# The down projection's weights issued behind the third unit's operand rows

## The chip, the cores and the metric

One Trainium2 chip, all 8 cores. Each core takes an eighth of the batch and runs the same program; the cores do not talk to each other. The metric is the device time in microseconds of the slowest core. The kernel before took 226.16 us, the median of three runs (225.56 to 226.20).

## What is computed

Two layers, each a cross attention and a feed-forward part, every part behind a layer norm and added to x (64 batches of 64 x 256). The reference, cut:

```python
x = x + attention_L0(layernorm(x), ctx, ctx, gamma)          # 8 heads of 8 rows, softmax over 256 keys
x = x + experts_L0(layernorm(x), gate_w, bias,               # 16 routed experts, top 4, and a shared one
                   w_gate, w_up, w_down, sw_gate, sw_up, sw_down)
x = x + attention_L1(layernorm(x), ctx, ctx, Wq, Wk, Wv, Wo)
x = x + ffn_L1(layernorm(x), w1, w2, w3)                     # weights rounded to -1, 0, 1; hidden size 704

# experts_L0, for each of the 17 experts
acc = acc + cw[:, None] * (silu(x @ wg.T) * (x @ wu.T) @ wd.T)
```

`wg` and `wu` of all experts are the kernel's `w_gu`, `wd` of all experts is its `w_d`, `w1` and `w2` are `w12`.

## The kernel before, in words

A core has 8 batches and treats them in four units of two batches, so that a unit has 128 rows. Each unit goes through stages: the operand rows of the first attention (A, N, O, P), its score maxima (H, M), its exponentials (X) and values (V), its quotient (G, F), the router (R), nine expert groups (E, Y, T, Z), the second attention (C) and the last block (D). The units overlap: while unit 0 is in its experts, unit 1 is in its first attention, and so on.

The order of the work is written out by hand. `ORDER` holds one list for each engine; an item such as `2A3` is unit 2, stage A, step 3. Each engine's program runs down its list, with semaphores in front of what has to wait. The list of SP (the sync engine) is a list of DMA issues. SP has one DMA queue, ACT has a second one. Nothing decides the order at run time: an issue that has to wait holds everything behind it in its list.

The steps that matter here:

- `0L0` to `0L8` (`load_weights`, L476): the nine groups of the gate and up weights, 512 KB each (the first 256 KB), into four staging slots in `late_1`. From `0L4` on an issue waits until POOL has split the group that had the slot before.
- `0L9` (L478): `wd`, all 17 experts' down weights, one DMA of 2176 KB. It has its own buffer and no wait. Its one reader is the down projection, stage Z on PE (`down`, L1307), which waits for it before its first matmul (`0Z0`).
- `0L10` (L481): the last block's first two weight matrices, `w12`, 1408 KB, into the staging slots; it waits until POOL has split all nine groups. `0L11` (L484, L486): `w3`, 640 and 64 KB.
- `uA2`, `uA3` (L442, L446, `send_rows`): unit u's split rows, written to a scratch tensor `rows` in HBM. `uP0` (L457, `fetch_rows`): unit u's operand rows read back from it into `aug`, 4 DMAs of 192 KB. For unit 1 both stand in ACT's list (`1P0`, `1P1`, `1P2`), for units 2 and 3 in SP's. The third unit is unit 2.
- `uM0` (L464, `send_maxima`): unit u's transposed maxima, two DMAs of 16 KB into `aug`. The exponentials' scores on PE (`1X0`, L1214) wait for them.
- On ACT, `0Q0` (L696, L698) takes the absolute sums of w1 and w2 as soon as `w12` is there, `0Q1` (L702) that of w3. `0E0` and `0E1` (L682) are the tanh of the first two expert groups, and `1X0`, `1X1` (L645) the first exponentials of unit 1. Their order in ACT's list:

```python
... 0R2 0R3 0Q0 0E0 0Q1 0E1 1X0 1X1 0T0 0T1 1X2 1X3 ...
```

- On PE, `0E0 0E1 1X0 0T0 0W22 0W23 0S0 0T1 1X2` is the corresponding stretch: two expert groups (L1287), unit 1's first scores (L1214), the transposes of the hidden values (L1295), the sum over the weights' absolute values (`0S0`, L1149), the second scores.

Of the kernel before, what the change touches and what calls it, by code (L numbers as in the profile page):

```python
# [32 lines left out]
class Chain:  # L33
# [14 lines left out]
RING = True  # L48
ORDER = {
    "SP": """  # L50
    0N0 0N1 1N1 2N0 0L2 1N0 0L0 0L1 0I1 0L3 2N1 0L9 0L4 3N0 0L6 0L5 0L7 0L8 2A2 2A3 0I0 3N1 2P0 0L10 0L11 1M0
    3A2 2M0 3A3 1G0 3P0 2G0 3M0 3G0 0D25 1D25 2D25 3D25
    """,
    "POOL": """
    0I0 0A0 0I1 0I2 1A0 0I3 2A0 0U0 0U1 0U2 0U3 0U4 0U5 0U6 0U7 0U8 3A0 0R0 0C0 1R0 2R0 0D2 1C0 0D17 3R0 2C0 1D2
# [1419 lines left out]
```

## Time and profile before

| | us |
|---|---|
| median of 3 runs | 226.16 (225.56 to 226.20) |
| the profiled execution, device time | 224.6 |
| its span, slowest core (core 0) | 222.6 |
| spans of all cores | 219.6 to 222.6 |
| PE busy | 193.4 (87%) |
| DVE busy | 164.4 (74%) |
| ACT busy | 111.4 (50%) |
| POOL busy | 38.4 (17%) |
| DMA: moved by core 0 | 16.46 MB, 74 GB/s over the span |

The profile shows the slowest core, core 0, unless a core is named. The span runs from the first to the last instruction; the device time of the same execution is 2.0 us more. All times in the rows are microseconds from the span's start. Engines: PE matmul, PEld its weight loads, DVE, ACT, POOL, SP; a name with a q (SPq, ACTq) is the engine's own sequencer, which issues DMAs.

### The profile page before, as it was taken

The numbers are of one execution on the slowest core, as the hardware profiler recorded it, in microseconds if no ns is written. First come the engines' busy times: TensorE is split into PE (matmuls) and PEld (weight loads), VectorE is DVE, ScalarE is ACT, GpSimd is POOL, SyncE is SP. The second block draws the span as 40 slices with busy tenths as digits, with TensorE's granted clock in tenths as the row PEclk, the third lists the DMA queues.
The fourth block names the chain that finished last, engine by engine and source line by source line (L and its number), as shares of the span: only waits on it lengthen the run. The fifth ranks groups of instructions, "written<-read, shape, count | busy, mean of one in ns | idle before, by whom it ended". The sixth has DMA issues, their size and how long they took to land.

```text
span 222.6 us, 3967 instructions; the slowest of 8 cores (219.6 to 222.6 us)
## 1 busy us (share of the span) xinstructions
PE 193.4 (87%) x1384; PEld 138.6 (62%) x1384; DVE 164.4 (74%) x450; ACT 111.4 (50%) x232; POOL 38.4 (17%) x43
## 2 busy tenths in 40 slices
PE   1768699966899999979989999999999999977784
PEld 0645574454657765646767777666867777854562
DVE  4896940299884996487899996624788779999873
ACT  3556458731778138666652345845542433533341
POOL 7428744580000000020000100000000010110100
PEclk9965555699679999999999999999999999999999
DMA  6999999568500002250100000001000000000001
GB/s 116 253 286 324 271 245 201 162 141 264 178 27 0 0 0 82 58 133 8 42 0 1 0 9 0 1 3 30 18 3 0 1 0 4 0 0 24 0 27 47
DMA packets 10139, 16.46 MB, mean 74 GB/s; under 512 B 2024, under 2 KB 7560, under 8 KB 9864
## 3 DMA queue, kind: packets, MB, share of 16 engines
q1 hardware_dynamic: 8856, 14.64, 23.8%
q10 hardware_dynamic: 1264, 1.57, 3.1%
q8 instruction: 11, 0.18, 0.4%
q14 instruction: 8, 0.07, 0.1%
HBM read 12.44 MB, written 2.88 MB: 69 GB/s over the span
## 4 chain that ended last, share of the span: by engine, by line
PE 50%; DVE 27%; issue 5%; DMA 5%; SPq 5%; ACT 5%; POOL 1%; ACTq 0%; DVEq 0%
PE GU L1287 15%; DVE mneg L862 9%; PE Y L1307 8%; PE OD L1238 6%; SPq L524 4%; DVE taken L894 3%; PE S L1214 3%; PE GU L1295 2%; DMA proj<-in_w_proj 2%; PE GU L1319 2%; DVE work L955 2%; DMA taken<-od_sb 2%; PE OD L1136 2%; PE S L1391 2%; ACT kmask L725 1%
## 5 line engine op out<-in xcount | busy, mean ns | idle before, releaser
L1287 PE MATMUL GU<-wgu_h,yT_split 128*128 128x512 f32 (+1 forms) x144 | 53.2, 418 | 0.3
L1307 PE MATMUL Y<-wd,work 128*128 128x256 f32 x136 | 35.1, 385 | 0.1
L862 DVE TENSOR_REDUCE mneg<-S 128x4 f32<-128x1024 f32 x27 | 32.1, 1219 | 2.4 <-PE S L1184 2.3
L1287 PEld LDWEIGHTS GU<-wgu_h,yT_split 128*128 128x128 f32 x144 | 27.6, 196 | 9.7 <-issue 2.4
L645 ACT ACTIVATE E<-S 128x1024 f32<-128x1024 f32 x30 | 29.7, 1026 | 7.5 <-PE S L1214 5.3
L1287 PE MATMUL GU<-wgu_l,yT_split 128*128 128x512 f32 (+1 forms) x72 | 28.3, 393 | 0.0
L1307 PEld LDWEIGHTS Y<-wd,work 128*128 128x128 f32 x136 | 23.9, 191 | 4.1 <-issue 0.8
L682 ACT ACTIVATE work<-GU 128x256 f32<-128x256 f32 (+1 forms) x36 | 13.4, 373 | 24.2 <-PE GU L1287 24.2
L939 DVE SCALAR_TENSOR_TENSOR work<-work,GU 128x256 f32<-128x256 f32 (+1 forms) x36 | 14.5, 402 | 12.6 <-ACT work L682 12.5
L691 ACT COPY work<-GU 128x256 f32<-128x256 f32 (+1 forms) x36 | 12.9, 362 | 21.1 <-PE GU L1295 20.7
L569 POOL TENSOR_TENSOR wgu_l<-late,wgu_h 128x1024 fp32r<-128x1024 f32 (+1 forms) x9 | 19.9, 2238 | 10.4 <-ACT wgu_h L605 10.4
L955 DVE SCALAR_TENSOR_TENSOR work<-work,cw,GU 128x128 f32<-128x128 f32 x64 | 19.3, 344 | 0.9
L1238 PE MATMUL OD<-E,vpad 128*32 128x256 f32 x256 | 19.6, 434 | 0.0
L560 POOL TENSOR_TENSOR c_rstd<-c_ve,mhalf 128x1 f32<-128x1 f32 x4 | 2.2, 547 | 78.1 <-DVE c_ve L830 78.1
L1287 PEld LDWEIGHTS GU<-wgu_l,yT_split 128*128 128x128 f32 x72 | 14.2, 198 | 1.7
L1295 PE MATMUL GU<-ident,work 128*128 128x128 f32 x68 | 14.0, 286 | 0.3 <-DVE work L955 0.2
L862 DVE TENSOR_REDUCE mneg<-GU 128x4 f32<-128x1024 f32 x5 | 6.1, 1219 | 10.0 <-PE S L1184 9.9
L1184 PE MATMUL S<-aug 24*128 24x256 f32 x108 | 9.6, 376 | 3.8 <-DVE mneg L862 2.2
L1295 PEld LDWEIGHTS GU<-ident,work 128*128 128x128 f32 x68 | 8.6, 142 | 5.0 <-DVE work L955 1.3
L1238 PEld LDWEIGHTS OD<-E,vpad 128*32 128x32 f32 x256 | 7.3, 119 | 6.7 <-issue 3.3
L1136 PE MATMUL Y<-ones 128*128 128x128 f32 x48 | 10.7, 366 | 0.8 <-DVE ones L780 0.8
L1214 PE MATMUL S<-aug 26*128 26x256 f32 (+1 forms) x120 | 10.4, 372 | 0.7 <-DVE yT_split L881 0.5
(206 smaller groups left out, 327.3 us busy)
## 6 DMA issues: line engine op xcount, KB each, us to landing
late<-in_w_gu SPq DMA_DIRECT2D x8, 512.0 KB, 7.1
wd<-in_w_d SPq DMA_DIRECT2D x1, 2176.0 KB, 12.6
aug<-rows SPq DMA_DIRECT2D x8, 192.0 KB
late<-in_w SPq DMA_DIRECT2D x1, 1408.0 KB, 7.9
rows<-xs SPq DMA_DIRECT2D x4, 256.0 KB, 5.2
aug<-rows ACTq DMA_DIRECT2D x4, 192.0 KB
taken<-od_sb SPq DMA_DIRECT2D x24, 32.0 KB, 1.9
late<-in_w SPq DMA_DIRECT2D x1, 640.0 KB, 7.5
```

What stands on the lines that cost most here:

```text
L569: pool.tensor_tensor(wgu_l[:, group(k)], stage_at[k % 4][:, 0:n], wgu_h[:, group(k)].bitcast(F32), ALU.subtract).then_inc(split_l.sem, 1)
L645: act.activation(E[m % 2][:, g0:g0 + 2, :, :].rearrange("p a b c -> p a (b c)"), score_buffer(u, "X", k)[:, :, :], ACT.Exp, scale=float(DH ...
L682: act.activation(th[m % 2][:, 0:gates], GU[m % 2][:, 0:gates], ACT.Tanh, scale=0.5)\
L862: dve.tensor_reduce(dst, score_buffer(u, "H", k)[:, :, :].rearrange("p v (c l) -> p v c l", c=2), AX.X, ALU.max, negate=True).then_inc(s1_ ...
L939: dve.scalar_tensor_tensor(g1[m % 2][:, 0:gates], th[m % 2][:, 0:gates], 1.0, GU[m % 2][:, 0:gates], ALU.add, ALU.mult).then_inc(g1_ready. ...
L955: ins = dve.scalar_tensor_tensor(h[m % 2][:, i * P:(i + 1) * P], g1[m % 2][:, i * P:(i + 1) * P], cw[u % 2][:, e:e + 1], GU[m % 2][:, (2 + ...
L1136: pe.matmul(idle, ones[:, :], ones[:, :], start=True, stop=True)
L1214: ins = pe.matmul(dst[i][:, v, c * L:(c + 1) * L], kaug[u % 2][r, s, c * P:(c + 1) * P], qaug[u % 2][r, s, :], start=True, stop=(u > 0))
L1238: ins = pe.matmul(OD[32 * g:32 * g + 32, half], vpad[u % 2][:, c, at:at + 32], E[m % 2][:, g, c, :], start=(s == 0 and c == 0), stop=(s % ...
L1287: ins = pe.matmul(GU[m % 2][:, 0:width], b[:, c, :], a[:, at:at + width], start=(i == 0), stop=(i == len(parts) - 1))
L1295: ins = pe.transpose(GU[m % 2][:, i * P:(i + 1) * P], h[m % 2][:, i * P:(i + 1) * P], ident[:, :])
L1307: ins = pe.matmul(Y[:, 0:L], hT[m % 3][:, i * P:(i + 1) * P], wd[:, e, :], start=(e == 0), stop=(e == NX - 1))
```

## The change

`0L9` moves down SP's list, from behind the first four weight groups to behind the third unit's operand rows (`2P0`). No instruction is added or removed, and the other engines' lists are the same.

```diff
 ORDER = {
     "SP": """
-    0N0 0N1 1N1 2N0 0L2 1N0 0L0 0L1 0I1 0L3 2N1 0L9 0L4 3N0 0L6 0L5 0L7 0L8 2A2 2A3 0I0 3N1 2P0 0L10 0L11 1M0
-    3A2 2M0 3A3 1G0 3P0 2G0 3M0 3G0 0D25 1D25 2D25 3D25
+    0N0 0N1 1N1 2N0 0L2 1N0 0L0 0L1 0I1 0L3 2N1 0L4 3N0 0L6 0L5 0L7 0L8 2A2 2A3 0I0 3N1 2P0 0L9 0L10 0L11 1M0 3A2 2M0
+    3A3 1G0 3P0 2G0 3M0 3G0 0D25 1D25 2D25 3D25
     """,
```

SP, the front of its list, where the down weights stood between unit 2's context (`cx`) and the fifth weight group (lines with - are before, with + the change):

```order
 L476 DMA late<-in_w_gu 128x1024
 L505 DMA cx<-in_ctx 128x256
-L478 DMA wd<-in_w_d 128x4352
 L476 DMA late<-in_w_gu 128x1024
 L503 DMA xr<-in_x 128x256
```

The fifth group, unit 3's `xr` and all that follows now stand one transfer further forward.

SP, the place behind the third unit's operand rows, with what stands there now and what each issue waits for, in the changed program:

```order
L505 DMA cx<-in_ctx 128x256
L457 DMA aug<-rows 24x4x512 [waits s2_ready,rows_out1,rows_out0]
L457 DMA aug<-rows 24x4x512 x3
L478 DMA wd<-in_w_d 128x4352
L481 DMA late<-in_w 128x2816 [waits split_l]
L484 DMA late<-in_w 128x5x256 [waits tail_zeroed]
L486 DMA late<-in_w 64x256
L464 DMA aug<-mT 4x4x256 [waits mt_copied]
L464 DMA aug<-mT 4x4x256
```

The down weights now stand ahead of w12, w3 and unit 1's maxima (`aug<-mT`), and behind the read of the third unit's rows.

ACT, the stretch that reads w12 and w3, the same in both programs:

```order
L673 ACTIVATE sc_e<-S 128x16 [waits logits_ready]
L696 ACTIVATE w1q,wabs<-late 128x1408 [waits w12_in]
L698 ACTIVATE w2q,wabs<-late 128x1408
L682 ACTIVATE work<-GU 128x128 [waits gu_ready]
L702 ACTIVATE w3q,wabs<-late 128x1536 [waits w3_in]
L682 ACTIVATE work<-GU 128x256 [waits gu_ready]
L645 ACTIVATE E<-S 128x1024 [waits pv_done,s2_ready] x2
```

Nothing moved here; the rows show what stands behind the waits for w12 and w3.

## Rows read from the trace of the kernel before

**Rows 1.** Spans and mean granted clock of the cores.

```profile
core 0: 222.6 us, clock 0.916
core 1: 220.1 us, clock 0.930
...
core 4: 222.0 us, clock 0.946
...
core 6: 220.8 us, clock 0.946
```

**Rows 2.** Windows, core 0: PE, PEld, DVE, ACT, POOL busy, PE clock, DMA share, GB/s.

```profile
14.00:20.00 6.00, 4.41 (x19) 3.31 (x19) 5.69 (x10) 4.59 (x9) 2.24 (x3) 0.50 0.98 325
44.00:50.00 6.00, 3.73 (x28) 3.07 (x32) 5.93 (x7) 2.28 (x5) 5.13 (x3) 1.00 0.58 131
50.00:58.00 8.00, 4.94 (x46) 3.57 (x46) 7.29 (x15) 2.40 (x6) 0.55 (x1) 0.92 0.80 270
58.00:62.00 4.00, 4.00 (x20) 3.10 (x12) 3.79 (x11) 3.13 (x6) 0.00 (x0) 0.50 0.22 74
```

**Rows 3.** DMA issues: KB each, median us from issue to landing.

```profile
wd<-in_w_d SPq DMA_DIRECT2D x1, 2176.0 KB, 12.6
...
late<-in_w SPq DMA_DIRECT2D x1, 1408.0 KB, 7.9
...
rows<-xs ACTq DMA_DIRECT2D x2, 256.0 KB, 8.5
...
late<-in_w SPq DMA_DIRECT2D x1, 64.0 KB, 7.6
```

**Rows 4.** Timeline of SP's issues: start, us, what.

```profile
9.94 0.44 SPq L478 DMA_DIRECT2D wd<-in_w_d  x1
...
43.23 1.57 SPq L457 DMA_DIRECT2D aug<-rows  x4
48.65 0.36 SPq L481 DMA_DIRECT2D late<-in_w  x1
...
51.08 0.87 SPq L486 DMA_DIRECT2D late<-in_w  x1
57.97 1.27 SPq L464 DMA_DIRECT2D aug<-mT  x2
```

**Rows 5.** Who waited for whom, core 0: total, times, longest us.

```profile
SPq L457 <- DMA rows<-xs: 1.0, 1, 1.0
...
ACT xs L617 <- DMA rows<-xs: 0.7, 1, 0.7
```

**Rows 6.** The same view of core 6, 38 to 43 us.

```profile
PE GU L1184 <- DMA aug<-rows: 0.9, 1, 0.9
```

**Rows 7.** Timeline of PE, core 4, unit 1's first scores.

```profile
41.19 0.39 PE L1184 MATMUL GU<-aug 24*128 24x256 f32 x2 [1.59 <-ACT E L645]
```

**Rows 8.** Timeline of ACT around w12's and w3's first readers.

```profile
56.55 1.38 ACT L696 ACTIVATE w1q<-late 128x1408 bf16<-128x1408 f32 x1 [0.47 <-DMA late<-in_w]
...
59.20 0.19 ACT L698 ACTIVATION_READ_ACCUMULATOR w2q<-late 128x1 f32 x1
59.84 0.28 ACT L682 ACTIVATE work<-GU 128x128 f32<-128x128 f32 x1 [0.46 <-PE GU L1287]
60.02 1.48 ACT L702 ACTIVATE w3q<-late 128x1536 bf16<-128x1536 f32 x1
...
62.40 0.38 ACT L682 ACTIVATE work<-GU 128x256 f32<-128x256 f32 x1 [0.82 <-PE GU L1287]
63.13 1.94 ACT L645 ACTIVATE E<-S 128x1024 f32<-128x1024 f32 x2 [0.35 <-PE S L1214]
```

**Rows 9.** Timeline of PE: what follows on those, and wd's first matmuls.

```profile
62.30 0.80 PE L1214 MATMUL S<-aug 26*128 26x256 f32 x8
...
65.13 0.51 PE L1214 MATMUL S<-aug 26*128 26x256 f32 x8 [0.26 <-ACT E L645]
...
70.33 0.60 PE L1307 MATMUL Y<-wd,work 128*128 128x256 f32 x2
```

## The prediction, made blind

> **What bounds the kernel now.** I read the spans of the cores first, then the DMA share in windows, then the landings and SP's issues, and last who waits on ACT and PE where those transfers end. The spans [rows 1] say that the cores differ by up to 3 us though they run one program: core 0 (222.6) and core 4 (222.0) are late, core 1 (220.1) is not. The metric is the slowest core, so a term counts most where it falls on a late core. The windows [rows 2] show where the DMA engines are the limit: from 14 to 20 us their share is 0.98, and what they carry there is almost all `wd` (issued at 9.94, landed 12.6 us later, so at 22.5 [rows 3, 4]). From 44 to 50 they are only 0.58 busy (the third unit's rows), from 50 to 58 they are 0.80 busy with w12 and w3. PE meanwhile is no steady bound: it is busy 4.94 of the 8 us from 50 to 58, and DVE 7.29. The reader should see two things: `wd` takes about 7 us of a full DMA queue at a time when nobody needs it (its first matmul starts at 70.33 [rows 9]), and the place where it goes has free DMA time ahead of it but a reader right behind it: ACT waits 0.47 us for w12 as it is [rows 8], and everything ACT does for the experts and for unit 1's exponentials stands behind that wait.
>
> **The front: what is taken away.** `wd` is 128 rows of 17 KB (128x4352 in the order's row), and ACT's own queue, with unit 1's rows, shares the engines with it: a write of 256 KB took 8.5 us to land [rows 3]. ACT waited 0.7 us for one of them [rows 5], and the read of unit 1's rows is issued behind it. The Trainium skill, DMA: Bandwidth & Descriptors, section on queues, rings and completion order, says that an engine goes round between the queues and switches only at whole packets. By that rule the small packets of ACT's rows are starved by large ones, the trace agrees (8.5 us), and the front would gain what I give it here. What is it worth? Unit 1's first scores on PE waited 0.9 us for these rows on core 6 [rows 6]. On core 4 PE stood for 1.59 us before the same matmuls [rows 7]; the view names an ACT instruction there, which I take for a landing of the same rows. Core 0, whose mean clock of 0.916 is the lowest [rows 1], reached that place later than its rows, and PE did not wait there. Without `wd` the rows land 1 to 2 us earlier, so the two waits go: up to 1.6 us on core 4, 0.9 on core 6, 0 on cores 0 and 1. On the slowest core, core 0, I count this term as 0, bounds 0 and -1.6. Everything behind the old place of L478 (fifth group, `xr` of unit 3) lands earlier too, but POOL's splitting sets when a group is issued and ACT's list when it is read, so that is worth nothing. SP's own 0.44 us for the issue [rows 4] moves to a place where SP next waits until 48.65 for POOL, and is free at both ends.
>
> **The new place: when do w12 and w3 land?** The four reads of the third unit's rows go out at 43.23, after a wait of 1.0 us for the rows' write [rows 4, 5]. With less in the queue ahead I let them start 1.0 earlier (bounds: 0 and 2 earlier). I count DMA time from where the share begins to rise, 44 now, 43.0 then. All of this is one queue, SP's, in order. The fetch needs 0.58 x 6 = 3.5 us of full DMA time, w12 and w3 need 0.80 x 8 = 6.4 [rows 2]. `wd` is 2176 KB = 2.23 MB, at the 325 GB/s of the window in which it ran alone: 6.9 us.
> - Packed without a gap: 43.0 + 3.5 + 6.9 + 6.4 = 59.8 for the end of w3. w12 is two thirds of the last term (1408 of 2112 KB) and ends 2.1 earlier, 57.7.
> - With nothing of `wd` in the holes of the fetch, which then takes its 6 us: 62.3 and 60.2.
> - Middle: w12 59.0, w3 61.0. By the same count w3 ends at 58.0 now and lands at 51.08 + 7.6 = 58.7, so 0.7 is added: w12 lands at 59.7, w3 at 61.7. Now w12 lands at 48.65 + 7.9 = 56.55. It is late by 3.1 us; the two packings and the two bounds on the fetch give 0.9 to 5.4.
>
> **What a late w12 costs.** ACT's idle time between w12 and the exponentials is 0.46 + 0.82 + 0.35 = 1.6 us [rows 8]: that is all the slack there is. Walked through: w12 59.7, the two absolute sums end 2.84 later (56.55 to 59.39), 62.5; the tanh of group 0, then the sum of w3 from 62.7 (w3 has been there since 61.7) to 64.3; the tanh of group 1, exponentials from about 64.6 instead of 63.13. That is +1.5. PE's second scores of unit 1, at 65.13, wait for just these exponentials with no time to spare (0.26 idle [rows 9]), and PE is dense after that, so I see nothing that gives it back. DVE's part of group 0 and 1 waits for the same tanhs and moves with them. The maxima of unit 1 (issued at 57.97 [rows 4]) now stand in the queue behind `wd`, w12 and w3 and land about 62.5 to 63; PE's first scores at 62.30 wait for them for up to 0.7 us, which ends before 64.6 and is covered. If w12 were on time, this wait would be the next to show. `wd` itself lands about 54 to 55, 15 us ahead of 70.33: no wait. Bounds of the term: 0.9 - 1.6, so 0, and 5.4 - 1.6 = 3.8.
>
> **The sum.** 0 (front, on the slowest core) + 1.5 (w12) = +1.5 us. Against the profiled execution, 224.6 (span 222.6 and 2.0 around it), this gives 226.1; the median of the runs, 226.16, lies 1.6 above that execution, and the same +1.5 gives **227.7**. A measurement of this kernel can tell about 0.3%, 0.7 us, from no change.
>
> A page bears on the rate. The Trainium skill, HBM Reference, specifications, gives about 358 GB/s for each of two cores that both stream. By that, `wd` would take 6.2 us and w12 with w3 6.0, w12 would be late by 2.1 and the sum would be +0.5. The trace does not agree: 325 in the best window and 270 for w12 and w3, and I stay with the rows.
>
> **The rivals.**
> - *Faster, by the front* (0.18). The mechanism is unit 1's rows: they land 2 us earlier, PE's wait before L1184 goes on the cores that have it, and DVE's chain of maxima starts earlier. It decides if w12 comes no more than 1.6 us late (the slack), which needs the third unit's fetch 2 us earlier and `wd` packed into the holes behind it. For it: 0.42 of the DMA time from 44 to 50 is free [rows 2]. Against it: core 0 has no such wait to lose. Price: core 4 goes from 222.0 to 220.4, core 6 from 220.8 to 219.9, core 0 stays unless its late clock is chance; I take -1.0 for the slowest core: 225.2.
> - *No change* (0.20). The queue carries more than 270 to 325 GB/s, or `wd` hides in the holes: w12 is 1 to 2.2 us late, the slack of 1.6 takes it, and the order does something that nobody feels. Time 226.2 to 226.7. That the change does not do what it says belongs here; the order of SP excludes it.
> - *Slower, as forecast* (0.50): w12 late by 2.3 to 4.4, 226.9 to 229.
> - *Slower, by the clock* (0.12). PE's clock is at half, 1.2 GHz, from 58 to 62, after a stretch in which PE was busy 4.94 of 8 us [rows 2]. If the new stall keeps it low for 3 us more, eight score matmuls take 0.80 and not 0.51 [rows 9], so 3 us of work cost some 1.5 more: 229.2.
>
> **How the numbers follow.** The likeliest case gives 227.7. The range reaches from the faster rival's 225.2 to the clock's 229.2: outside lie half of the faster case and the upper end of the late w12 with a clock loss, under 2 in 10. Faster 0.18: the first rival. Same: 0.20, and 0.05 of the forecast's lower edge, 0.25. Slower: 0.45 + 0.12 = 0.57.
>
> **What would show it.** Right: `wd` issued near 43 to 44 and landed near 54 to 55; "ACT w1q L696 <- DMA late" grown from 0.5 to about 3.5 us; w12 landing about 11 us after its issue and not 7.9; the exponentials L645 of unit 1 later against the maxima before them by about 1.5; the DMA share from 14 to 20 well under 0.98 and ACT's rows landed in 3 to 5 us. Wrong: if w12's landing moves by less than 1.6, the forecast falls with the step on the packing; if ACT waits as forecast and the spans are not longer, PE had slack behind 65 that I do not see; if spans differ before 50 us, the front is worth more than 0 on the slowest core.

## The result, and the profile after

The changed kernel took 230.14 us (median of 3 runs, 229.59 to 230.39) against 226.16 before: a ratio of 1.0181 (95% interval 1.0151 to 1.0212), so it is slower by 4.0 us. A second measurement of it, in group 2 below, gave 1.0271 (1.0228 to 1.0315), 6.1 us. The two intervals do not touch, so ratios of different groups are less certain against each other than their intervals say. The forecast was +1.5 us. Where a distance in us stands below beside a ratio, it is the ratio less one, times 226.16. Some executions of every kernel run some per cent longer at a lower clock on the cores of one die; the ratios leave them out, the medians in us do not.

The spans of the cores (profiled execution 230.39 us; the slowest span is 228.3). With [rows 1]: every core is longer, and the one that was slowest, core 0, is so no more.

```profile
core 0: 227.9 us, clock 0.918
core 1: 228.3 us, clock 0.907
core 2: 225.5 us, clock 0.915
core 3: 224.6 us, clock 0.924
...
core 5: 228.3 us, clock 0.894
```

The windows of core 0 after (us; PE, PEld, DVE, ACT, POOL busy; PE clock; DMA share; GB/s), to be read against [rows 2]:

```profile
14.00:20.00 6.00, 3.55 (x19) 2.67 (x18) 5.69 (x10) 4.49 (x9) 1.98 (x4) 0.54 0.39 132
44.00:50.00 6.00, 4.19 (x30) 3.73 (x29) 5.72 (x10) 0.44 (x2) 4.06 (x4) 0.88 0.90 227
50.00:58.00 8.00, 6.32 (x39) 4.92 (x39) 7.60 (x14) 0.96 (x3) 0.10 (x1) 0.71 0.99 335
58.00:62.00 4.00, 1.54 (x5) 0.86 (x4) 1.53 (x6) 0.98 (x1) 0.00 (x0) 0.89 0.98 328
62.00:66.00 4.00, 1.39 (x11) 1.13 (x12) 1.36 (x7) 4.00 (x9) 0.00 (x0) 0.53 0.16 55
66.00:73.00 7.00, 7.00 (x42) 4.17 (x41) 3.16 (x8) 4.04 (x6) 0.00 (x0) 0.54 0.01 2
```

The same two last windows before the change:

```profile
62.00:66.00 4.00, 3.60 (x34) 2.31 (x37) 3.18 (x13) 3.09 (x6) 0.00 (x0) 0.80 0.10 33
66.00:73.00 7.00, 7.00 (x52) 4.86 (x45) 4.13 (x8) 5.83 (x8) 0.00 (x0) 1.00 0.01 2
```

The reader should see three things. From 14 to 20 the DMA engines are at 0.39 where they were at 0.98. From 44 to 62 they are now full (0.90, 0.99, 0.98). From 58 to 66 PE is busy 2.93 of 8 us (1.54 + 1.39), where it was 7.60 (4.00 [rows 2] and 3.60), and behind that hole its clock is at half, 1.2 GHz, for nearly all of the 7 us from 66 to 73 (0.54 on average), in which it was at 2.4 before.

The DMA issues of core 0 (KB each, median us to landing), against [rows 3]:

```profile
wd<-in_w_d SPq DMA_DIRECT2D x1, 2176.0 KB, 12.6
...
late<-in_w SPq DMA_DIRECT2D x1, 1408.0 KB, 13.9
...
rows<-xs ACTq DMA_DIRECT2D x2, 256.0 KB, 2.3
...
late<-in_w SPq DMA_DIRECT2D x1, 64.0 KB, 13.9
```

SP's issues, core 0, against [rows 4]:

```profile
42.77 1.57 SPq L457 DMA_DIRECT2D aug<-rows  x4
44.38 0.37 SPq L478 DMA_DIRECT2D wd<-in_w_d  x1
47.13 0.36 SPq L481 DMA_DIRECT2D late<-in_w  x1
...
55.76 1.26 SPq L464 DMA_DIRECT2D aug<-mT  x2
```

`wd` landed at 57.0 (44.38 + 12.6), w12 at 61.0 (47.13 + 13.9), 4.5 later than before, though it was issued 1.5 earlier. Who waited, core 0, against [rows 5]:

```profile
ACT w1q L696 <- DMA late<-in_w: 6.9, 1, 6.9
...
PE S L1214 <- DMA aug<-mT: 3.7, 1, 3.7
```

The first replaces a wait of 0.5 [rows 8]. The second is new: the maxima, 16 KB, stand in the queue behind more than 4 MB. ACT's timeline on core 0, against [rows 8]:

```profile
61.02 1.38 ACT L696 ACTIVATE w1q<-late 128x1408 bf16<-128x1408 f32 x1 [6.94 <-DMA late<-in_w]
...
63.91 1.47 ACT L702 ACTIVATE w3q<-late 128x1536 bf16<-128x1536 f32 x1
...
65.38 0.37 ACT L682 ACTIVATE work<-GU 128x256 f32<-128x256 f32 x1
65.64 1.93 ACT L645 ACTIVATE E<-S 128x1024 f32<-128x1024 f32 x2
```

PE's timeline on core 0, against [rows 9]:

```profile
59.15 0.39 PE L1287 MATMUL GU<-wgu_h,yT_split 128*128 128x512 f32 x1
63.26 0.80 PE L1214 MATMUL S<-aug 26*128 26x256 f32 x8 [3.73 <-DMA aug<-mT]
65.41 0.48 PE L1295 MATMUL GU<-ident,work 128*128 128x128 f32 x1 [1.35 <-DVE work L948]
...
68.48 1.93 PE L1238 MATMUL OD<-E,vpad 128*32 128x256 f32 x16
...
75.08 0.60 PE L1307 MATMUL Y<-wd,work 128*128 128x256 f32 x2
```

The account of core 0: it reaches the new place 2.0 us earlier than before (DVE's first reciprocal of unit 0 at 45.5 and not 47.5, so it waits the longer), w12's first reader starts 4.5 later (56.55 to 61.02), the exponentials 2.5 later (63.13 to 65.64), the first matmul on `wd` 4.8 later (70.33 to 75.08), the end 5.3 later (222.6 to 227.9). So 2.0 of the late landing went into ACT's slack, 2.5 was left, and 2.2 came on top between 65.6 and 75.1. That second part goes with PE's clock: the sixteen L1238, for one, take 1.93 us here and took this before, at 65.57:

```profile
65.57 1.07 PE L1238 MATMUL OD<-E,vpad 128*32 128x256 f32 x16
```

In the window from 66 to 71 us the granted clock was 1.00 on all eight cores before. After, cores 0, 1 and 2 of the eight read:

```profile
66.00:71.00 5.00, 5.00 (x34) 2.81 (x34) 3.16 (x8) 4.04 (x6) 0.00 (x0) 0.50 0.00 0
...
66.00:71.00 5.00, 4.47 (x32) 2.36 (x32) 3.19 (x8) 4.07 (x6) 0.00 (x0) 0.53 0.01 3
...
66.00:71.00 5.00, 4.22 (x39) 2.78 (x39) 3.88 (x11) 4.20 (x6) 0.00 (x0) 1.00 0.02 6
```

Cores 4 to 7 read 0.50, 0.63, 0.50 and 0.50, and core 3 reads 1.00, as core 2 does. From the exponentials to the first matmul on `wd` it is 7.5 and 7.2 us on cores 2 and 3, and 9.2 to 10.1 on the six others; before it was 7.2 to 7.4 on all.

### The profile page after: what moved, and what is told of

Its sections match the earlier page's. It is cut to its first block, busy times and chain, and to the rows that moved or that the text cites. A ratio compares the mean times of both kernels' runs of the same rounds, so it can differ in the third digit from the quotient of the medians.

```text
span 228.3 us, 3967 instructions; the slowest of 8 cores (224.6 to 228.3 us)
## 1 busy us (share of the span) xinstructions
PE 200.2 (88%) x1384; PEld 142.6 (62%) x1384; DVE 166.7 (73%) x450; ACT 110.9 (49%) x232; POOL 38.4 (17%) x43
## 4 chain that ended last, share of the span: by engine, by line
PE 52%; DVE 22%; DMA 8%; ACT 6%; issue 5%; SPq 4%; POOL 2%; ACTq 0%; DVEq 0%
PE GU L1287 15%; PE Y L1307 8%; PE OD L1238 8%; DMA late<-in_w 5%; DVE mneg L862 5%; SPq L524 4%; PE S L1214 3%; PE GU L1295 2%; DVE taken L894 2%; DVE work L955 2%; DMA taken<-od_sb 2%; PE Y L1136 2%; PE OD L1136 2%; PE S L1391 2%; PE S L1184 1%
## 5 line engine op out<-in xcount | busy, mean ns | idle before, releaser
L1287 PE MATMUL GU<-wgu_h,yT_split 128*128 128x512 f32 (+1 forms) x144 | 53.8, 423 | 0.3
L1238 PE MATMUL OD<-E,vpad 128*32 128x256 f32 x256 | 21.2, 462 | 0.0
L1136 PE MATMUL Y<-ones 128*128 128x128 f32 x48 | 11.7, 394 | 1.6 <-DVE ones L780 1.6
L1238 PEld LDWEIGHTS OD<-E,vpad 128*32 128x32 f32 x256 | 7.7, 124 | 7.2 <-issue 4.3
L1136 PEld LDWEIGHTS Y<-ones 128*128 128x128 f32 x48 | 9.8, 284 | 3.2 <-DVE ones L780 2.0
## 6 DMA issues: line engine op xcount, KB each, us to landing
wd<-in_w_d SPq DMA_DIRECT2D x1, 2176.0 KB, 12.6
```

Source lines behind the costliest of these rows:

```text
L1136: pe.matmul(idle, ones[:, :], ones[:, :], start=True, stop=True)
L1238: ins = pe.matmul(OD[32 * g:32 * g + 32, half], vpad[u % 2][:, c, at:at + 32], E[m % 2][:, g, c, :], start=(s == 0 and c == 0), stop=(s % ...
L1287: ins = pe.matmul(GU[m % 2][:, 0:width], b[:, c, :], a[:, at:at + width], start=(i == 0), stop=(i == len(parts) - 1))
```

## The experiments

Fourteen runs, in five groups; the runs of one group share a chip and the runs of the kernel before. Groups 2, 3 and 5 were on the same chip. For each one profiled execution was read by four marks, as means over the eight cores, in us from the span's start: *heads*, DVE's first reciprocal of unit 0 (what comes before the new place); *w12*, the start of its first reader on ACT; *exp*, unit 1's first exponential; *wd*, the first matmul on `wd`. In brackets the sums stand behind the exponentials, and no exponential waits for them. The last column is the ratio of times to the kernel before. Groups are numbered 1 to 5 in the order they ran.

| kernel | heads | w12 | exp | wd | group | ratio (95%) |
|---|---|---|---|---|---|---|
| before | 45.7 | 55.0 | 61.1 | 68.4 | | |
| after | 47.6 | 60.6 | 65.3 | 74.3 | | 1.0181 (1.0151 to 1.0212) |
| after_again | 47.3 | 60.5 | 65.3 | 74.7 | 2 | 1.0271 (1.0228 to 1.0315) |
| wd_twice | 46.4 | 60.5 | 65.2 | 74.8 | 1 | 1.0230 (1.0195 to 1.0265) |
| wd_half_late | 46.8 | 57.3 | 62.6 | 70.3 | 3 | 1.0102 (1.0062 to 1.0142) |
| wd_mid | 47.0 | 56.2 | 67.2 | 76.3 | 1 | 1.0330 (1.0297 to 1.0363) |
| warm_stall | 46.9 | 60.0 | 65.5 | 73.2 | 1 | 1.0388 (1.0336 to 1.0441) |
| sums_later | 47.1 | (73.0) | 63.7 | 72.3 | 2 | 1.0163 (1.0133 to 1.0193) |
| sums_max | 47.7 | (73.0) | 63.8 | 72.3 | 2 | 1.0140 (1.0122 to 1.0158) |
| sums_later_early_wd | 46.9 | (70.1) | 62.0 | 69.4 | 3 | 1.0039 (1.0026 to 1.0051) |
| wd_quarter_mid_free | 47.6 | (70.8) | 62.7 | 70.1 | 3 | 1.0046 (1.0030 to 1.0062) |
| wd_last | 48.3 | 56.9 | 63.4 | 70.9 | 1 | 1.0101 (1.0062 to 1.0140) |
| last_alone_2 | 48.3 | 56.9 | 63.3 | 70.9 | 5 | 1.0101 (1.0070 to 1.0132) |
| wd_old_and_last | 46.7 | 55.6 | 61.7 | 69.5 | 2 | 1.0044 (1.0008 to 1.0079) |
| old_and_last_2 | 47.6 | 56.4 | 62.5 | 70.3 | 5 | 1.0036 (1.0009 to 1.0063) |
| wd_after_fifth | 51.8 | 60.6 | 66.5 | 73.9 | 4 | 1.0185 (1.0161 to 1.0209) |

### The same kernel again, and wd at both places

`after_again` is the changed kernel.

> The changed kernel once more, for a second profile of eight cores: 229.5 to 230.7. Theory A: w12 lands at 60 to 61 on all cores, and PE's clock is at half again for 7 to 17 us around 55 to 73 on most. Cores whose clock returns only at 46 to 51 us: 3 to 6 of 8 if the empty front does it, 0 to 2 if it was chance.

It took 231.9 us, above what was expected, and its marks are those of the first profile to 0.4 us: the late w12 and the clock behind it recur. `wd_twice` loads `wd` at both places, so that the front is as full as before and the late queue as after:

```diff
-0N0 0N1 1N1 2N0 0L2 1N0 0L0 0L1 0I1 0L3 2N1 0L9 0L4 ... 2P0 0L10 0L11 1M0
+0N0 0N1 1N1 2N0 0L2 1N0 0L0 0L1 0I1 0L3 2N1 0L9 0L4 ... 2P0 0L9 0L10 0L11 1M0
-                    pe.wait_ge(wd_in.sem, 16)
+                    pe.wait_ge(wd_in.sem, 32)
```

> The down weights loaded twice, at the old and at the new place, the down projection waits for both: the front is that of before, the queue in front of w12 that of the change. Theory A: w12 lands near 61, ACT waits 3 to 7 us, the time is 229.5 to 231.5. Theory B (the front is to blame): 226 to 227.5.

231.24 us, between the two measurements of the changed kernel, and w12 is as late as there. The late queue makes a loss of that size without any help of the emptied front.

### Half of wd late

```diff
+ 0L9:  wd[:, 0:8, :]  <- w_d   (old place)
+ 0L12: wd[:, 8:17, :] <- w_d   (new place; the matmuls wait for both)
```

> The first 8 experts of wd (1024 KB) at the old place, the other 9 (1152 KB, 1.18 MB) behind the third unit's rows, so half of what the change puts in front of w12. Theory (w12 and the maxima are late by what stands ahead of them in the queue, beyond the DMA time left free by the fetch): w12 lands 3.3 to 3.6 us sooner than in the changed kernel, at 57 to 58, ACT waits for it by no more than about 1 us, unit 1's first exponential is within 1 us of the kernel before, and the time is 226.0 to 227.3, so three quarters or more of the loss goes. Rival (each byte late costs the same): half of the loss stays, 228.0. Rival (the loss is made by PE's clock, which stays at half whenever PE has a stall there): about 228 too, with first exponentials on time but the first matmul on wd late by 1 to 2 us.

227.98 us, +2.3. The first theory, by which three quarters of the loss would go (226.0 to 227.3), was wrong; both rivals had about 228. w12 landed in the range expected (57.3), but the exponentials came 1.5 later than before (62.6 against 61.1), where the theory wanted no more than 1 and the rival on the clock none. The clock has a part all the same: cores 0 and 3 read 0.65 and 0.69 from 66 to 71, the six others 1.00, and from the exponentials to the first matmul on `wd` it is 9.9 and 8.7 us on these two, 7.2 to 7.3 on the others. So the result does not choose between the rivals; both links of the chain are in it. (The profiled execution took 226.8 us, one of the two fastest of six, so its marks rather understate the loss.)

This run gives the size of the first term. The late half is 1.18 MB, 3.5 us at the 335 GB/s of the window above, and w12 is late by 2.3 (57.3 against 55.0). All of it is 2.23 MB, 6.7 us, and w12 is late by 5.6. Either way about 1 us is swallowed by what was free around the fetch and the rest arrives at w12 (1.1 to 1.2 us by this rate, 0.8 to 1.1 by 351 GB/s, the mean of the eight cores of the changed kernel from 50 to 58). Core 3 of this run, ACT:

```profile
58.66 1.38 ACT L698 ACTIVATE w1q<-late 128x1408 bf16<-128x1408 f32 x1 [3.68 <-DMA late<-in_w]
```

### wd between w12 and w3

```diff
-2P0 0L9 0L10 0L11 1M0
+2P0 0L10 0L9 0L11 1M0
```

> The down weights between w12 and w3. w12 on time (56.5), w3 and unit 1's maxima late by 7 us (65 to 66). Theory A says the whole queue counts: ACT then stands before w3's sum and PE before the maxima, exponentials at 66 to 67, time 229 to 231.5. Rival: only the wait for w12 itself costs; then 226 to 227.

w12 is nearly on time (56.2) and the kernel is the slower for it, 233.18 us, above the 229 to 231.5 expected. The wait went from w12 to w3, which has the sum `0Q1` and the same exponentials behind it. That it costs more than in the changed kernel has a reason in SP's list: `wd` now stands behind w12, and w12's issue waits until POOL has split all groups. So `wd` goes out at 47.3 to 51.0 on the eight cores, where the changed kernel has 43.6 to 45.1, and the free DMA time ahead of w12 is lost: on core 0 the share from 44 to 50 is 0.42, against 0.90. Core 0, ACT:

```profile
68.21 1.48 ACT L702 ACTIVATE w3q<-late 128x1536 bf16<-128x1536 f32 x1 [5.52 <-DMA late<-in_w]
```

### The readers taken out of the way

`sums_later` is the changed kernel with ACT's sums of the weights (and what DVE and PE do with them) behind unit 1's exponentials; no work is added. `sums_max` also issues unit 1's maxima from ACT's queue instead of SP's. The edits of ACT's and SP's lists:

```diff
-... 0R2 0R3 0Q0 0E0 0Q1 0E1 1X0 1X1 ... 0E3 0T2 0Q3 0T3 0E4 0T4 ... 0T7 0T8
+... 0R2 0R3 0E0 0E1 1X0 1X1 ... 0E3 0T2 0Q0 0T3 0E4 0Q1 0T4 ... 0T7 0Q3 0T8
 sums_max, further: ACT
-... 0R2 0R3 0E0 0E1 1X0
+... 0R2 0R3 1M0 0E0 0E1 1X0
 SP
-2P0 0L9 0L10 0L11 1M0 3A2
+2P0 0L9 0L10 0L11 3A2
```

> The changed kernel with ACT's absolute sums of w1, w2 and w3, PE's sum over them and their first quantising step moved about 12 us further back, so that the tanhs and exponentials no longer stand behind the wait for w12. Theory A (two waits, one on ACT for w12 and one on PE for unit 1's maxima, which queue behind w3): only the first goes, the exponentials start right after the maxima land, at 64 to 64.5 and not 65.6, and the time is 228 to 230. If ACT's wait was the whole loss: 226 to 227.

> The same, and unit 1's maxima sent over ACT's DMA queue instead of SP's. Theory A: both waits are gone, nothing before the first use of the down weights stands behind the queue, exponentials at 60 to 63 as before the change, time 225 to 227.5, the upper end if the clock's late return before 50 us (4 cores of 8 in the changed kernel, 1 in the one before) belongs to the empty front. Rival: the loss is in the DMA engines' or the clock's share that these waits do not explain, 228.5 or more.

229.62 and 229.03 us, beside 231.9 for the changed kernel in the same group. The first is as expected. For the second the theory, both waits gone and 225 to 227.5 us, missed; its time is the rival's, 228.5 or more, and its exponentials are at 63.8, no sooner than the first's. Their controls have `wd` at its old place and the same two edits (the second bears a name that does not fit it; it is the control of `sums_max`):

> The kernel before with the weight sums moved behind unit 1's exponentials, the control for that reorder without the late wd. Theory: the reorder by itself costs what the expert stretch showed in the two kernels that had it (0.9 us from the first matmul on wd to the first output copy) and gives ACT 2.8 us earlier tanhs: 226.0 to 227.0, first exponential at 59 to 61. So in the changed kernel the reorder took back more than the half us that its time shows. Rival (the reorder costs nothing): 225.0 to 226.0, and the changed kernel's loss does not hang on ACT's place for the sums beyond what was seen.

> The kernel before with the weight sums behind unit 1's exponentials and unit 1's maxima on ACT's DMA queue, wd at its old place. Theory: nobody waits for w12, w3 or the maxima in the shared queue any more; as PE waited less than 0.3 us for the maxima in the kernel before, moving them gives nothing beyond the reorder alone: within 0.5 of it. Rival (the maxima in SP's queue held PE back also in the kernel before, by the half us that the changed kernel won back): 0.5 faster than the reorder alone.

226.91 and 227.03 us: the reorder costs 0.9 by itself, and moving the maxima costs nothing that can be measured. So a late `wd` costs 1.0163 - 1.0039, 2.8 us, where ACT does not wait for w12, and 1.0140 - 1.0046, 2.1 us, where the maxima have their own queue too, against 6.1 in the same group with both waits in place. About two thirds of the 6.1 are then these two waits and what follows from them, half if the first measurement of the changed kernel (4.1) is taken instead. The differences are taken across two groups on one chip; by the intervals they are good to 0.5 to 0.7 us. The maxima did not get free by leaving the queue: they still had to get through engines full of `wd` and w12. PE, core 2 of `sums_max` (issued on ACT at 56.17):

```profile
62.72 0.80 PE L1217 MATMUL S<-aug 26*128 26x256 f32 x8 [2.17 <-DMA aug<-mT]
```

Four of its cores (1, 2, 5, 7) waited 1.4 to 2.8 us for them; in the control no core did. These four are also the ones whose clock is low from 66 to 71 (0.50 to 0.78, the other four 1.00), and from the exponentials to the first matmul on `wd` they take 8.8 to 10.0 us, the others 7.5. So what is left of the loss has the same two links, a wait of PE and the clock behind it.

### PE kept busy in the stall

20 keep-warm steps more (each two matmuls on ones, whose output nothing reads, so 40 matmuls), in PE's stall:

```diff
-0E0 0E1 1X0 0T0 0W22 0W23
+0E0 0E1 0W40 ... 0W51 1X0 0W52 ... 0W59 0T0 0W22 0W23
```

> The changed kernel with 20 keep-warm matmuls (128x128 ones on ones, not part of the result) on PE in the stall: 12 before unit 1's first transposed scores and 8 behind them. Theory A, in two parts: w12 late costs about 2.5 us directly, and another 2 us come from PE's clock, which stays at half until about 72. If the stall's idleness keeps the clock down, it is at full by 65 to 68 here and the time is 227.5 to 229. If the clock is not moved by this, the time is 230 or more (20 matmuls at 0.1 to 0.2 us each can add up to 2 us where PE is not stalled).

234.91 us, slower, also than `wd_twice` in the same group (231.24), and well above the 227.5 to 229 expected if the clock came back. It did come back. Core 1 of this run waited 6.2 us for w12, as core 0 of the changed kernel did (6.9), and its windows are to be read with those of core 0 above:

```profile
62.00:66.00 4.00, 4.00 (x41) 3.75 (x40) 2.00 (x9) 4.00 (x8) 0.00 (x0) 1.00 0.10 31
66.00:73.00 7.00, 6.92 (x65) 4.61 (x63) 3.77 (x10) 6.13 (x11) 0.00 (x0) 1.00 0.00 0
```

Core 0 of this run came late and waited only 1.8 us for w12. Its windows also show what follows 40 us on:

```profile
62.00:66.00 4.00, 4.00 (x29) 3.67 (x28) 3.67 (x15) 2.70 (x6) 0.00 (x0) 0.91 0.31 102
66.00:73.00 7.00, 6.93 (x73) 5.20 (x72) 2.36 (x5) 4.64 (x7) 0.00 (x0) 1.00 0.00 0
98.00:106.00 8.00, 5.04 (x59) 3.16 (x54) 4.85 (x12) 4.15 (x5) 1.21 (x2) 1.00 0.47 104
106.00:114.00 8.00, 7.83 (x49) 4.86 (x49) 4.30 (x9) 2.72 (x8) 0.00 (x0) 0.57 0.03 7
```

The clock is full from 66 to 71 on all eight cores, and the first matmul on `wd` comes 1.1 earlier than after, in spite of the added matmuls. But the 1.1 are gone again at DVE's next reciprocal (L894), 98.3 on average against 98.1 after. And from 106 to 114 the clock is at 0.57, where core 0 of the changed kernel has 1.00, behind a stretch in which PE was busy 5.04 of 8 us (6.62 there); six of the eight cores have such a low stretch between 98 and 114, cores 4 and 6 have none. So the clock's part of the loss at 66 to 75 is shown (it goes when PE has matmuls in the stall), but not as time won. Where the 1.1 go before 98, and why a second low stretch follows, is open.

### wd behind the maxima, with and without the old load

`wd_last` puts `wd` behind all that anybody waits for; `wd_old_and_last` does so and also loads it at the old place, so that only the front differs between the two.

```diff
 wd_last
-2P0 0L9 0L10 0L11 1M0 3A2
+2P0 0L10 0L11 1M0 0L9 3A2
 wd_old_and_last: the same, with 0L9 at its old place too, and the wait for 32
```

> The down weights issued behind w12, w3 and unit 1's maxima (0L10 0L11 1M0 0L9). Theory A, the queue in front of w12: w12 lands at 56.5 or earlier, ACT's wait for it is at most 1 us, the clock is back at full by 64 on most cores, and the time is 224.5 to 226.6. The down weights land at about 67, before their first use at 70. Theory B, the empty front of the queue (other waits, other clock between 12 and 50) costs part of the 4 us: the time stays at 227.5 or more although w12 is on time.

> The down weights loaded at the old place and again behind unit 1's maxima; the down projection waits for both. The front is that of before, the rest that of wd_last. If the empty front made wd_last 2 us slower than before (clock back at 46 to 49 us on 6 of 8 cores), this one is at 225.5 to 227 and has at most 2 such cores. If the late load itself cost it (landing at 71, or the rows of unit 3 behind it), 227.5 to 228.5.

> wd behind unit 1's maxima alone, once more, now beside its partner on one chip. Theory A (the emptied front costs about 1 us): 1.0 us above the partner, 227.5 to 228.5. Theory C (the emptied front costs nothing): within 0.4 of the partner, both at 227.0 to 228.0.

> wd at its old place and behind unit 1's maxima, once more, beside its partner. Theory A: 1.0 us below the partner, 226.5 to 227.3, with the maxima's heads (DVE's first reciprocal of unit 0) at 47.3 or later on fewer cores. Theory C: within 0.4 of the partner.

228.02 and 228.71 us alone, 227.07 and 227.08 with the front filled: twice the same pair, 1.0101 against 1.0044 on two chips, and 1.0101 against 1.0036 in one group on one chip. The 224.5 to 226.6 that the first theory gave `wd_last` was missed, and the theory that the emptied front costs something had the right side in both pairs. So an emptied front costs 1.3 to 1.5 us where no wait for w12 hides it; by the intervals each of the two is good to about 1 us. Two things follow. First, with w12 out of danger about half of the loss is gone (2.3 us are left of 4.1 or 6.1) even though `wd` now lands at 66 to 73 and is awaited on a few cores. Core 2 of `last_alone_2`:

```profile
73.44 0.67 PE L1307 MATMUL Y<-wd,work 128*128 128x256 f32 x2 [1.60 <-DMA wd<-in_w_d]
```

Second, the front is worth something, with the other sign than the faster rival gave it. The clock is the suspect: *heads* is 48.3 both times alone, 46.7 and 47.6 with the front filled, and cores on which it is late (47.3 or more) mostly had the half clock until 42 us or longer. In the first pair such cores are 7 of 8 against 2 of 8, but in the second 6 against 6, where fewer were expected with the front filled; over all profiled kernels they are 36 of 64 with an empty front and 20 of 48 with a full one (`wd_half_late` and `wd_after_fifth` left out). Chance could give that. It also matters which core is meant: over the executions in the second pair's ratios the mean of all eight spans is 223.1 against 222.7, 0.4 more, and the mean device time, which is the slowest core's, 1.3 more (228.4 against 227.1). So the time is shown and its cause is not.

### wd behind the fifth gate group

```diff
-0L3 2N1 0L4 3N0 0L6 ... 2P0 0L9 0L10
+0L3 2N1 0L4 3N0 0L9 0L6 ... 2P0 0L10
```

> wd behind the fifth gate group and unit 3's input (issued at 20 instead of 9.9), so that the front from 14 to 20 us is as empty as in the changed kernel and unit 1's rows land at 17 to 19, while nothing stands in front of w12. It separates the front from the late queue. Theory A (an empty front costs by itself, 1 us as in the pair with wd behind the maxima and with wd at both places): 226.6 to 227.3, the maxima's heads at 47.3 or later on more cores than in the kernel before. Theory B (the front gives the 1 to 2 us of the first waits back, as the prediction's faster rival has it): 224.5 to 225.4. Theory C (neither: the front is worth nothing and the difference of that pair was chance or the end of the queue): 225.6 to 226.5, w12 landed at 53 to 57.

230.58 us, and none of the three theories: *heads* is at 51.8, 6.1 late on average. This place is worse than it looks in SP's list. Core 2, windows, then ACT's largest wait for a DMA from 20 to 48 us:

```profile
24.00:28.00 4.00, 3.21 (x19) 2.65 (x20) 3.84 (x9) 1.29 (x4) 3.35 (x2) 0.50 1.08 320
...
40.00:44.00 4.00, 0.88 (x16) 0.91 (x16) 0.00 (x0) 2.88 (x3) 1.86 (x1) 0.50 0.94 310
```

```profile
ACT wgu_h L605 <- DMA late<-in_w_gu: 5.3, 1, 5.3
```

The queue is full from 24 to 44 with gate groups and rows, each with a reader close behind, and PE ends up busy 0.88 of 4 us. It did not separate what it was sent for, but it shows that the old place was no waste: of the places tried ahead of other large loads, the old one, 9.9 us, is the only one where 7 us of DMA have no near reader behind them.

## Why the prediction was wrong

- *The front, 0 on the slowest core.* The mechanism was there: the share from 14 to 20 fell to 0.39, ACT's rows landed in 2.3 us and not 8.5 (3 to 5 forecast), the read of unit 1's rows went out at 24.8 and not 26.4 (on the mean of the cores 25.1 and not 25.8). The Trainium skill, DMA: Bandwidth & Descriptors, on queues, rings and completion order, has an engine change queues only at whole packets; the 8.5 and the 2.3 agree with it. The waits of cores 4 and 6 for these rows [rows 6, 7] are gone too, but cores 0 and 7, which come to that place sooner than the rows this time, have one of 0.9 us each. And the heads come no sooner (47.6 on average against 45.7), and the pair above gives the emptied front +1.3 to +1.5 us. In the changed kernel itself this is mostly hidden: a core that comes late finds w12 there (core 2 did not wait), and `wd_twice`, with the front filled, was no faster.
- *When w12 lands: the step that failed.* The sum let the third unit's fetch start 1.0 earlier and `wd` pack half into the gaps around it, which swallows 3.8 of its 6.9 us and makes w12 3.1 late. `wd` landed at 57.0 and not at 54 to 55, and core 0's w12 came 4.5 late, inside the bounds of 0.9 to 5.4 but well above the value taken; over eight cores it is 5.6, with about 1 us swallowed, for the whole and for half of `wd` alike. The fetch is one part: it went out 0.5 earlier on core 0 (42.77), and on the mean of the cores no earlier at all (42.3 against 42.2), because SP's wait for the rows' write stayed (1.1 us, 1.0 before) with the front empty. Idle engines are not the other part: the share from 44 to 50 was 0.90, and the forecast's half packing would have left it at 0.79 (0.58 and half of the free 0.42). On core 0 the first transfer of w3 landed 0.5 behind w12, where it was 1.6 behind before, so w12 shared the engines with w3 at its end; that this is the rest of the miss is not shown.
- *The core it was counted on.* Core 0's w12 landed at 56.5, but on other cores at 53.3 to 56.4, because they were ahead. After, w12 lands at 59.7 to 61.1 on every core, set by the DMA queue and no longer by when the core got there. So cores 1 to 7 lose 5.7 us there on average, and being ahead is worth nothing. A forecast on the slowest core alone missed that the others would overtake it.
- *What a late w12 costs.* The walk through ACT was right: 1.6 us of slack taken, 2.0 measured; from w12 to the exponentials 4.9 forecast, 4.6 measured.
- *The maxima, "up to 0.7 us and covered".* They landed at 63.26, near the 62.5 to 63 forecast, but PE stood there from 59.5 and not from 62.30, so the wait was 3.7 on core 0, and 2.6 to 3.5 on cores 4, 6 and 7. It was covered by ACT, as said, for the exponentials; but not for PE, which stood still with it.
- *The clock, a rival at 0.12 and nothing in the sum: the second step that failed, and the larger one.* It happened on six of eight cores and cost 2.2 us on core 0; the rival's price was 1.5. That rival needed a stall of PE that the forecast itself predicted, so its chance should not have been a small one beside the forecast: it is the next link of the same chain. With 2.5 for w12 (1.5 forecast) and 2.2 for the clock (nothing in the sum) core 0 has its +4.8 at the first matmul on `wd`, and +5.3 at its end. The profiled executions differ by 5.8, 224.6 against 230.39; the medians show 4.0 because the execution profiled before lay 1.6 under its median and the one profiled after 0.25 above.
- *The rate.* It was not what failed. Core 0 shows 335 and 328 GB/s in its full windows, against 325 taken for `wd`, and the eight cores from 50 to 58 show 306 to 391, 351 on average, at shares of 0.94 to 0.99. The 270 that the forecast read as the rate of w12 and w3 belonged to a window with a share of 0.80; full, it would be 338. The Trainium skill, HBM Reference, specifications, has about 358 GB/s a core with both of a pair streaming. The mean of 351 agrees with it, and with that figure the forecast would have been further off, +0.5.

The rivals "faster" (225.2) and "no change" (226.2 to 226.7) are excluded by the interval. The range, up to 229.2, was too short since it added the clock to the likeliest w12 term and not to its upper bound: 3.8 and 1.5 would have been 231.5.

## What to carry to other kernels

A transfer that nobody reads for 50 us was cheapest here where the queue is full but has no near reader. Moved in front of a transfer that is awaited, it added its full duration, less about 1 us that was free in the queue, to that landing. Look for all readers behind it, the smallest too: the 16 KB maxima kept PE waiting 3.7 us behind the megabytes ahead of them. And if a new wait lets PE stand still, count the granted clock afterwards as part of the same forecast, on every core and not only on the slowest.

## What the hardware showed that was not expected

- After PE had been busy 2.93 of 8 us (58 to 66), its clock was at 1.2 GHz until about 72 while PE was busy 7.00 of 7 us (66 to 73, 0.54); sixteen matmuls of 128x256 took 1.93 us in place of 1.07.
- With matmuls put into the stall all eight cores were at 2.4 GHz from 66 to 71, but a new stretch at half clock came between 98 and 114 us on six of them, which the kernel without them had not.
- Two 16 KB transfers on a second, empty queue still kept PE waiting for up to 2.8 us while the first queue moved 128-row transfers of 17 and 11 KB a row, at a DMA share of 0.98 (core 2 of `sums_max`, 50 to 60 us).
- A front with less DMA traffic was slower by 1.3 to 1.5 us, measured twice, by the slowest core; its cause is not settled.
